# Rounding the last layer's weights to eight bits: earlier loads, additions begun during the softmax, subtractions on VectorE

**Profiler page.** The page is one execution under the profiler, slowest core; times in us unless marked ns, Lnnn a source line. Parts: engine busy times, 40 slices in busy tenths (PEclk is TensorE's granted clock), DMA queues, the critical chain, the costliest instruction groups (busy, mean ns, idle before and its releaser), DMA issues.

```text
span 115.9 us, 1899 instructions; the slowest of 8 cores (113.4 to 115.9 us)
## 1 busy us (share of the span) xinstructions
PE 80.1 (69%) x486; PEld 43.4 (37%) x486; DVE 88.0 (76%) x166; ACT 56.0 (48%) x98; POOL 64.4 (56%) x91
## 2 busy tenths in 40 slices
PE   3939959999999839819619569472029615939970
PEld 1338735433463635412203143150013204829530
DVE  0313456472699998999697999999799997699981
ACT  0975599604592892923977551431603404423110
POOL 6304000003498875995759948937487499599000
PEclk9999995555555555785996785999656995555699
DMA  2999999989600000000000000000000000000002
GB/s 58 197 253 272 354 308 371 325 306 336 235 14 0 0 0 3 0 0 0 0 0 0 3 6 0 0 0 0 0 0 0 0 0 3 0 3 6 3 0 91
DMA packets 2605, 9.11 MB, mean 79 GB/s; under 512 B 417, under 2 KB 1314, under 8 KB 1954
## 3 DMA queue, kind: packets, MB, share of 16 engines
q1 hardware_dynamic: 2160, 8.78, 24.6%
q10 hardware_dynamic: 434, 0.20, 0.6%
HBM read 8.72 MB, written 0.26 MB: 78 GB/s over the span
## 4 chain that ended last, share of the span: by engine, by line
DVE 29%; PE 25%; issue 25%; POOL 6%; ACT 5%; DMA 5%; DVEq 1%; SPq 1%; POOLq 0%; ACTq 0%
DMA ctxT<-in_ctxT 5%; PE bank L538 4%; PE bank L532 3%; PE bank L503 3%; DVE q L1122 3%; DVE late L1251 3%; DVE pparts L1076 3%; PE bank L563 2%; DVE b_hq L1195 2%; PE bank L684 2%; PE bank L561 2%; DVE late L1215 2%; PE bank L625 2%; PE bank L477 2%; DVE pparts L1265 1%
## 5 line engine op out<-in xcount | busy, mean ns | idle before, releaser
L470 PE MATMUL bank<-zeros 128*128 128x512 bf16 x70 | 25.4, 518 | 1.8 <-POOL eps L272 1.8
L319 POOL TENSOR_TENSOR pparts<-probs,pparts 128x512 bf16<-128x512 f32 x4 | 4.9, 1230 | 20.1 <-DVE pparts L1076 20.1
L470 PEld LDWEIGHTS bank<-zeros 128*128 128x128 bf16 x70 | 8.6, 126 | 12.5 <-issue 9.7
L314 POOL TENSOR_TENSOR raw<-raw,q 128x512 f32<-128x512 f32 x8 | 10.4, 1315 | 0.0
L326 POOL TENSOR_TENSOR w<-raw,q 128x512 bf16<-128x512 f32 x8 | 10.4, 1320 | 0.0
L831 ACT ACTIVATE probs<-bank,pad_col 128x512 f32<-128x512 f32 x8 | 5.4, 685 | 7.0 <-PE bank L563 7.0
L684 PE MATMUL bank<-d_xT,w 128*128 128x128 fp8e4 x64 | 7.4, 311 | 1.5 <-ACT d_xT L915 1.5
L684 PEld LDWEIGHTS bank<-d_xT,w 128*128 128x128 bf16 x64 | 6.8, 146 | 2.1 <-issue 2.0
L851 ACT ACTIVATE raw<-raw,winv 128x1024 f32<-128x1024 f32 x6 | 6.7, 1146 | 0.4 <-DVE winv L1105 0.4
L563 PE MATMUL bank<-qT,kT 32*64 32x256 bf16 x32 | 6.7, 416 | 0.0
L653 PE MATMUL bank<-cf,b_c 128*128 128x128 f32 x4 | 1.1, 361 | 7.8 <-DVE b_c L1025 7.8
(11 more groups left out here) (166 smaller groups left out, 208.1 us busy)
## 6 DMA issues: line engine op xcount, KB each, us to landing
raw<-in_w_gating SPq DMA_DIRECT2D x1, 2048.0 KB, 21.2
raw<-in_w_gate SPq DMA_DIRECT2D x1, 1024.0 KB, 9.7
raw<-in_w_up SPq DMA_DIRECT2D x1, 1024.0 KB, 12.3
raw<-in_w_down SPq DMA_DIRECT2D x1, 1024.0 KB, 15.9
raw<-in_w_linear SPq DMA_DIRECT2D x1, 1024.0 KB, 24.6
lnw<-in_ln_w SPq DMA_DIRECT2D x1, 512.0 KB, 25.3
tail<-in_w_tail SPq DMA_DIRECT2D x1, 386.0 KB, 21.6
cb<-in_consts_b SPq DMA_DIRECT2D x1, 384.0 KB, 6.7
```

The source lines that it names most:

```text
L314: G.tensor_tensor(raw8[:, w, part], raw8[:, w, part], magic[w][:, part], ALU.add).then_inc(E["w_add"], 1)
L470: mm(bank[at][:], zeros[:, 0:P], zeros[:], start=True, stop=True)
```

**Timings so far.**

| what | value |
|---|---|
| time, median of 2 executions (from 116.78 to 116.89) | 116.83 us |
| the profiled execution: its own time | 117.39 us |
| the profiled execution: span of the slowest core (113.4 to 115.9 over the cores) | 115.9 us |
| VectorE busy | 88.0 us, 76% |
| TensorE busy | 80.1 us, 69% |
| GpSimd busy | 64.4 us, 56% |
| ScalarE busy | 56.0 us, 48% |
| GpSimd, additions L314, 8 parts with `q3` and 4 with `pparts` | 10.4 us and 4.7 us |
| GpSimd, subtractions L326, 8 parts with `q3` and 4 with `pparts` | 10.4 us and 4.8 us |
| VectorE busy from 75 to 98 us | 21.55 of 23 us |
| VectorE in the chain that ended last | 29% of the span, "issue" 25%, TensorE 25%, GpSimd 6% |

**Reference program.**

```python
x = x + attention(layernorm(x), ctx, ctx, mask)          # stage a
x = x + ternary_ffn(layernorm(x))                        # stage b
x = x + wkv(w, u, layernorm(x), ctx)                     # stage c
x = x + L1_ffn(layernorm(x), w_gating, w_linear)         # stage d

def _qdot(x, w, out_dtype=BF16):
    return jnp.dot(x.astype(E4M3), w.astype(E4M3), preferred_element_type=out_dtype)

def L1_ffn(x, w_gating, w_linear):                       # (2, 256, 1024), (1024, 256)
    gate_value = jax.nn.gelu(_qdot(x, w_gating[0]))
    return _qdot(gate_value * _qdot(x, w_gating[1]), w_linear)
```

**Change tried.**

- `w_gating` is loaded as two transfers. The first goes ahead of the ternary weights and the second between `w_up` and `w_down`.
- `w_powers` and `w_constants` of the weights 0 and 1 stand in VectorE's order during the softmax, those of weight 2 before `w_ternary(2)`. The constants of weight 1 are in `late`, which stage c uses later.
- GpSimd keeps the additions in four parts, placed earlier: six are in its order ahead of the root of stage b's first tile. The last two are during stage c.
- The subtraction is one pass of VectorE over 128x2048 for each weight, in place of four parts of GpSimd.
- `w_add_columns` writes its unread result to `tern`, no longer to `w8`.

```diff
-        w_abs = w8[:, 0, :]
...
-        magic_02 = q3[:].rearrange("p t s a d -> p (t s a d)")
-        magic = (magic_02, d_p.rearrange("p t c n -> p (t c n)"), magic_02)
+        w_own = late[:, 0:HC * D // 2].bitcast(BF16)
+        w_pow = (q3[:].rearrange("p t s a d -> p (t s a d)"), w_own, q3[:].rearrange("p t s a d -> p (t s a d)"))
...
             sp.dma_start(cb[:, B_M2:B_ALL], consts_b[:, B_M2:B_ALL]).then_inc(E["ld_spread"], 16)
+            sp.dma_start(raw8[:, 0, :], w_gating[:, 0:HC * D]).then_inc(E["ld_g8"], 16)
             sp.dma_start(raw[:, 0, :], w_gate).then_inc(E["ld_g"], 16)
             sp.dma_start(raw[:, 1, :], w_up).then_inc(E["ld_u"], 16)
+            sp.dma_start(raw8[:, 1, :], w_gating[:, HC * D:2 * HC * D]).then_inc(E["ld_u8"], 16)
             sp.dma_start(raw[:, 2, :], w_down).then_inc(E["ld_d"], 16)
-            sp.dma_start(raw8[:, 0:2, :].rearrange("p a n -> p (a n)"), w_gating).then_inc(E["ld_g8"], 16)
...
-            def w_take_off(w, h):
-
-                pool.wait_ge(E["w_add"], W_PARTS * w + h + 1)
-                part = slice(h * 512, (h + 1) * 512)
-                G.tensor_tensor(w8[:, w, part], raw8[:, w, part], magic[w][:, part], ALU.subtract).then_inc(E["w_8"], 1)
...
+            w_put_on(0, 0)
+            w_put_on(0, 1)
             a_low(0, 0)
+            w_put_on(0, 2)
             a_low(0, 2)
+            w_put_on(0, 3)
             a_bias(0)
             decays()
             a_low(1, 0)
             a_bias(1)
+            w_put_on(1, 0)
             a_low(1, 2)
-            w_put_on(0, 0)
-            w_put_on(0, 1)
+            w_put_on(1, 1)
             variance(0, "b")
             root(0, "b")
-            w_put_on(0, 2)
-            w_put_on(0, 3)
-            w_take_off(0, 0)
-            w_take_off(0, 1)
-            w_take_off(0, 2)
+            w_put_on(1, 2)
+            w_put_on(1, 3)
             b_scales(0)
             variance(1, "b")
             root(1, "b")
-            w_take_off(0, 3)
...
-            w_put_on(1, 0)
-            w_put_on(1, 1)
-            w_put_on(1, 2)
             b_weigh(1)
...
-            w_put_on(1, 3)
             b_down_scale(1)
             variance(0, "c")
             root(0, "c")
-            w_take_off(1, 0)
-            w_take_off(1, 1)
-            w_take_off(1, 2)
+            w_put_on(2, 0)
+            w_put_on(2, 1)
             c_key_exponent(0)
-            w_put_on(2, 0)
             c_value_in(0)
...
             c_values(0)
-            w_take_off(1, 3)
+            w_put_on(2, 2)
             c_key_exponent(1)
+            w_put_on(2, 3)
             c_value_in(1)
             variance(0, "d")
             root(0, "d")
             c_value_now(1)
             c_values(1)
-            w_put_on(2, 1)
-            w_put_on(2, 2)
             variance(1, "d")
             root(1, "d")
-            w_put_on(2, 3)
-            w_take_off(2, 0)
-            w_take_off(2, 1)
-            w_take_off(2, 2)
-            w_take_off(2, 3)
...
-                A.activation(w_abs, raw[:, w, :], ACT.Abs, accum_out=asum[:, w:w + 1]).then_inc(E["w_abs"], 1)
+                A.activation(tern[:, w, :], raw[:, w, :], ACT.Abs, accum_out=asum[:, w:w + 1]).then_inc(E["w_abs"], 1)
...
+            def w_take_off(w):
+
+                dve.wait_ge(E["w_add"], W_PARTS * (w + 1))
+                V.tensor_tensor(w8[:, w, :], raw8[:, w, :], w_pow[w], ALU.subtract).then_inc(E["w_8"], 1)
...
             a_maxima(0, 3)
             a_maxima(1, 0)
+            w_powers(0)
+            w_constants(0)
             a_spread_maxima(0)
             a_maxima(1, 1)
             a_maxima(1, 2)
             a_maxima(1, 3)
             a_high(0, 0)
+            w_powers(1)
             a_spread_maxima(1)
             a_high(0, 1)
             a_high(0, 2)
             w_means()
+            w_constants(1)
             a_high(0, 3)
             a_low(0, 1)
             a_low(0, 3)
-            w_powers(0)
             a_inverse_sums(0)
             a_high(1, 0)
             a_normalise_heads(0)
             a_high(1, 1)
             a_high(1, 2)
-            w_constants(0)
...
             w_ternary(0)
             b_inverse_scale(0)
-            w_powers(1)
...
-            w_constants(1)
...
             b_gated(0, 1)
             b_integers(1)
+            w_take_off(0)
             b_weigh(0)
...
             b_hidden_integers(0, 1)
+            w_powers(2)
+            w_constants(2)
             w_ternary(2)
...
             normalise(0, "c", c_x)
+            w_take_off(1)
             b_hidden_integers(1, 1)
-            w_powers(2)
             c_exponents(0)
-            w_constants(2)
...
             normalise(0, "d", d_x)
             c_inverse(1)
+            w_take_off(2)
             c_quotient(1)
             c_sum(1)
```

More of the change, by code:

```diff
@@ L195, in build @@
         d_t, d_y = d_p, d_a
-        magic_02 = q3[:].rearrange("p t s a d -> p (t s a d)")
-        magic = (magic_02, d_p.rearrange("p t c n -> p (t c n)"), magic_02)
+        w_own = late[:, 0:HC * D // 2].bitcast(BF16)
+        w_pow = (q3[:].rearrange("p t s a d -> p (t s a d)"), w_own, q3[:].rearrange("p t s a d -> p (t s a d)"))
         d_o = sb("d_o", [P, TILES, D], BF16)
-        names = """ld_id ld_spread ld_x0 ld_x1 ld_kv ld_q ld_ctx ld_cb ld_mask ld_g ld_u ld_d ld_tail ld_lnw ld_g8 ld_l8 stored
+        names = """ld_id ld_spread ld_x0 ld_x1 ld_kv ld_q ld_ctx ld_cb ld_mask ld_g ld_u ld_d ld_tail ld_lnw ld_g8 ld_u8 ld_l8 stored
             p_set p_decay m_set w_abs w_sum w_scale w_inv w_rnd w_int w_tern w_and w_mag w_add w_8
@@ L313, in w_put_on @@
                 part = slice(h * 512, (h + 1) * 512)
-                G.tensor_tensor(raw8[:, w, part], raw8[:, w, part], magic[w][:, part], ALU.add).then_inc(E["w_add"], 1)
+                G.tensor_tensor(raw8[:, w, part], raw8[:, w, part], w_pow[w][:, part], ALU.add).then_inc(E["w_add"], 1)
             def a_low(t, c):
@@ L675, in d_up @@
                     pe.wait_ge(E["d_xTe"], t + 1)
-                    pe.wait_ge(E["w_8"], 2 * W_PARTS)
+                    pe.wait_ge(E["w_8"], 2)
                 if t == 1 and j >= 2:
@@ L693, in d_down @@
                     keep_clock(3, 4)
-                pe.wait_ge(E["w_8"], 3 * W_PARTS)
+                pe.wait_ge(E["w_8"], 3)
                 for c in range(HC):
@@ L840, in w_add_columns @@
                 act.wait_ge(E[loaded], 16)
-                if w:
-                    act.wait_ge(E["w_abs"], w)
-                A.activation(w_abs, raw[:, w, :], ACT.Abs, accum_out=asum[:, w:w + 1]).then_inc(E["w_abs"], 1)
+                A.activation(tern[:, w, :], raw[:, w, :], ACT.Abs, accum_out=asum[:, w:w + 1]).then_inc(E["w_abs"], 1)
             def w_half(buf, w, h):
@@ L1112, in w_powers @@
             def w_powers(w):
-                dve.wait_ge(E["ld_g8" if w < 2 else "ld_l8"], 16)
+                dve.wait_ge(E[("ld_g8", "ld_u8", "ld_l8")[w]], 16)
                 if w == 0:
                     dve.wait_ge(E["a_qT"], TILES)
[L1118 to L1122, removed]
+                elif w == 2:
+                    dve.wait_ge(E["w_8"], 1)
+                V.tensor_scalar(w_pow[w].bitcast(U16), raw8[:, w, :].bitcast(U16).rearrange("p (n two) -> p n two", two=2)[:, :, 1],
                                 0x7F80, None, ALU.bitwise_and).then_inc(E["w_and"], 1)
@@ L1126, in w_constants @@
                 dve.wait_ge(E["w_and"], w + 1)
-                V.tensor_scalar(magic[w], magic[w], 2.0 ** -6, 1.5 * 2.0 ** 20, ALU.max, ALU.mult).then_inc(E["w_mag"], 1)
+                V.tensor_scalar(w_pow[w], w_pow[w], 2.0 ** -6, 1.5 * 2.0 ** 20, ALU.max, ALU.mult).then_inc(E["w_mag"], 1)
+            def w_take_off(w):
+                dve.wait_ge(E["w_add"], W_PARTS * (w + 1))
+                V.tensor_tensor(w8[:, w, :], raw8[:, w, :], w_pow[w], ALU.subtract).then_inc(E["w_8"], 1)
             def b_centre(t):
@@ L1207, in c_exponents @@
                 dve.wait_ge(E["p_decay"], 1)
+                dve.wait_ge(E["w_8"], 2)
                 V.tensor_tensor_scan(c_o[:, t, :, :].rearrange(flat), decay[:].rearrange(flat), c_k[:, t, :, :].rearrange(flat),
@@ L1273, in d_powers @@
                 dve.wait_ge(E["d_a"], 4 * t + D_PARTS[h + 1] // 2)
-                dve.wait_ge(E["w_8"], 2 * W_PARTS)
                 V.tensor_scalar(part_of(d_p, t, h).bitcast(U16), part_of(d_a, t, h).bitcast(U16), 0x7F80, None,
```

**Estimate beforehand.** VectorE was taken to bound the kernel from about 44 us to the end. The terms 6.9 + 0.8 - 3.5 - 5.5 - 1 gave -2.3 us, taken as -1.3 for TensorE waits: 115.5 us, range 113.0 to 118.3 us.

**After the run.** The edit cost 3.1% of the run time.

The changed kernel is slower: a median of 120.19 us (119.7 to 120.97 in 11 runs) against 116.9 us for the kernel before on the same chips; the ratio is 1.0314, with a 95% interval from 1.0270 to 1.0359. The ratios in this document leave out executions that came out slower than the others of the same kernel (over 1.5% above the fastest, or one half of the chip over 1% longer than the other at a lower clock), so they differ a little from the ratio of two medians, which is 1.0281 here. The profiled execution took 120.48 us, with a span of 118.9 us on its slowest core.

What follows compares the result with a forecast made beforehand.

Steps and rivals of the forecast that it cites:

- the subtractions: On VectorE's own path: three added subtractions of about 2.3 us each, 6.9 us in all, scaled from a 128x512 addition of 0.69 us.
- their delay beside GpSimd: On VectorE: the three added subtractions take perhaps 0.8 us more where they run beside GpSimd.
- the relief at the end: At the end: GpSimd's last addition and four subtractions no longer lie beside VectorE's powers, constants and sums; 3.5 us back.
- the relief in the stages b and c: Between 48 and 98 us: some ten VectorE passes delayed beside GpSimd give back about 5.5 us.
- the loads and the moved passes: First exponential moves from 26.2 to about 29 us; powers and constants moved ahead give that back, and about 1 us more.
- waits at the end: At the end: part of the gain turns into waits for TensorE, so -2.3 us on paper is taken as -1.3 us.
- the row that was named: The VectorE row of 0.69 us, called a 128x512 addition, from which about 2.3 us for each subtraction was taken.
- its ten passes: The some ten delayed VectorE passes between 48 and 98 us that were to give back about 5.5 us.
- The case of a slower kernel that the prediction named: Late w_down delays exponentials and weights' means; softmax ends 3 us later, subtractions cost 7.7 against 8 us back: 119.5 us; 0.13.

**Why the prediction was wrong.**

The prediction was 115.5 us, a small gain; the time is 120.19 us, 3.1% slower. Its sum had a term for the subtractions and one for their delay beside GpSimd, one for the relief at the end, one for the relief in the stages b and c, one for the loads and the moved passes, and 1 us added for waits at the end.

**The loads: this is the step that failed, and the main cause of the outcome.** The new order of loads alone, put into the kernel before, made it 2.0% slower (120.46 against 117.83 us). The prediction saw rightly that 2 MB more ahead of `w_down` would put the first exponential at about 29 us. It then held that VectorE would fill part of the hole with the powers and constants that had been moved there, and that moving them out of the stretch behind the softmax would give back what the late start costs, and 1 us more. The hole stayed empty. On the slowest core of the changed kernel the moved passes of weight 0 run from 21.7 to 23.7 us, ahead of it; VectorE then waits 3.67 us for the first exponential:

```profile
21.71 1.23 DVE L1099 TENSOR_SCALAR q<-raw 128x2048 uint16<-128x2048 uint16 x1
23.05 0.69 DVE L1104 TENSOR_SCALAR q<-q 128x2048 bf16<-128x2048 bf16 x1
...
29.95 0.43 DVE L1056 CAST pparts<-probs 128x512 bf16<-128x512 f32 x1 [3.67 <-ACT probs L813]
30.29 1.22 DVE L1099 TENSOR_SCALAR late<-raw 128x2048 uint16<-128x2048 uint16 x1
```

The passes of weight 1 run behind the hole, where VectorE is packed, as weight 0's did before, and so nothing is saved in the softmax. From its first exponential to the first sum of stage a it even takes 18.1 us, where the kernel before takes 16.9 us, and 15.7 us with nothing but the loads changed. Moving weight 1's passes and GpSimd's additions out of the stretch behind the softmax does give back 2.3 us there, but 1.7 us are lost ahead of the first sum of stage a. The changed kernel with half of `w_gating` moved behind `w_down` fell from 1.0314 times the kernel before to 1.0057. So the late `w_down` costs 2.4 to 3 us of the measured time, where the term said 1 us gained.

**The slack was read on the wrong core.** The prediction took 26.2 us as the time of the first exponential, with `w_down` in at 20.9 us: 3.4 us of ScalarE's time free in between. The profiled core was one of two that lagged. On core 0 the exponential came at 23.88 us, right behind the sum of `w_down`. By the medians over the cores the delay is 5.0 us, not 3. The time is that of the slowest core, which hides some of it, as the laggards had 3.4 us to spare for a late load.

**The subtractions: right in size, though not by the row that was named.** They were put at 6.9 us and 0.8 us more beside GpSimd, 7.7 us; their spans sum to 7.74 us. The 2.3 us for each were said to follow from a 128x512 pass of 0.69 us, but four times that is 2.76 us, and no row read then gives 2.3 us; the row taken is also a multiplication (`b_hw<-b_h,lnw`) and no addition. Measured are 2.22 and 2.28 us, and 3.24 us beside GpSimd's additions. The kernel with the passes over 256 of 2048 columns was 5.7 points faster, 6.6 us, of which 5.4 us are in the stretch where the passes stand. They are on VectorE's path at full length.

**The relief in the stages b and c: right in kind, somewhat too large.** It was counted as 5.5 us. With the subtractions back on GpSimd, the stretch from the first sum of stage a to the second of stage c took 53.4 us, and with VectorE's three passes over 256 of 2048 columns, 2.1 us, in their place 51.1 us, which is 49.0 us without those passes: 4.4 to 4.5 us of relief. Some lengthened passes stay as they were, beside GpSimd work that stays: in the changed kernel the first normalising pass of stage c still takes 1.02 us, and `a_x` of the second tile in stage b 1.34 us, both as in the kernel before. The prediction does not name its ten passes, so it stays open whether these were among them.

**The end: right, in part by luck.** 3.5 us were counted there, less 1 us that would turn into waits for TensorE; 2.3 us came. VectorE's passes became faster, and it then waits three times for the GELU of the second tile:

```profile
109.69 0.42 DVE L1248 TENSOR_TENSOR pparts<-bank,pparts 128x256 bf16<-128x256 f32 x1 [0.39 <-ACT pparts L899]
110.55 0.42 DVE L1248 TENSOR_TENSOR pparts<-bank,pparts 128x256 bf16<-128x256 f32 x1 [0.43 <-ACT pparts L899]
111.40 0.42 DVE L1248 TENSOR_TENSOR pparts<-bank,pparts 128x256 bf16<-128x256 f32 x1 [0.43 <-ACT pparts L899]
```

The 32 products that this GELU reads take 3.57 us on a core with a granted clock of 0.50 (1.2 GHz), and 1.95 us where it was 1.00 (2.4 GHz). The core with the full clock throughout gained 3.8 us at the end (14.5 to 10.7), the six with 12.2 us or more gained 2.1 to 2.3 us. So 2.5 us were hit with the clock as it happened to be; at the full clock the term would have been too small. Whether the last subtraction lowers the clock, as TensorE idles 1.7 us for `c_y` behind it, stays open: two cores of eight had the full clock in the changed kernel, six with that pass cut short, but also five in the kernel with all of `w_gating` loaded behind `w_down`, where the pass has its full length.

Put together from the traces, by the medians of the cores: +7.7 us for the subtractions, -4.5 for the relief in the middle, -2.3 at the end, and +4.0 for the loads and the moved passes. The last is +6.3 ahead of the first sum of stage a (4.6 of it in the kernel before with only the loads changed, 1.7 from the moved passes and additions) and -2.3 behind it (the stretch of 55.7 us before is 53.4 us in the changed kernel with the subtractions back on GpSimd). Together that is +4.9 us, of which the slowest core shows 2.9 us, since in the kernel before the slowest core began its exponentials 2 us behind the others. The medians themselves give 4.8 us. The prediction's terms were +7.7, -5.5, -2.5 and -1. Of the 6.2 us between the two sums, 5 us are the step on the loads.

The case of a slower kernel that the prediction named, at 119.5 us, is what happened in kind: a late `w_down` that delays the exponentials, and subtractions at their full 7.7 us. It was given a chance of 13%. Its price is near the measured time partly by luck. It had the softmax end 3 us later, and it ends 4.2 us later on the slowest core (6.3 us by the medians); it had 8 us given back against the subtractions, and the relief measured 6.8 us (4.5 in the stages b and c, 2.3 at the end), with 2.3 us more from the moved passes.

What stays open: the part of the start that the loads do not explain, about 1.7 us by the medians, was not split by a run between the moved passes and GpSimd's additions beside the softmax. That they can hurt is seen in the kernel with all of `w_gating` behind `w_down` and weight 0's passes behind the first exponential, where the exponentials came in time and the first sum of stage a was still 5.3 us late. The rows point to the additions: three casts of the probabilities take 3.53 us beside them in the changed kernel, and 1.89 us in the kernel before with the same late loads. But no run took the additions away alone.

**What to carry to other kernels.**

Two loads of 1 MB put ahead of `w_down` on the one queue moved its arrival from 21.8 to 27.3 us on core 0. Before moving a load ahead, ask of each load behind it which engine waits for it and what stands behind that wait in the engine's order. Here the consumer was a side job, a sum of absolute values, that stood ahead of the softmax only by its place in ScalarE's order. Read slack on several cores, because the profiled one may be the one that has it. And work that is moved into a hole only helps if it runs in the hole: check that its own input lands before the hole, that it stands in the engine's order ahead of the instruction that waits, and that the load which brings its input does not itself make the hole.

**What the runs showed of the hardware that had not been expected.**

- The same 32 products of TensorE took 3.57 or 1.95 us in the same kernel on different cores, at a granted clock of 0.50 or 1.00, and with them the end of the kernel was 12.2 to 12.5 us or 10.7 us long. How many cores had the full clock changed from kernel to kernel, two of eight in the changed one and five of eight with all of `w_gating` loaded behind `w_down`, and no run isolates why.
- Twelve subtractions of 128x512 on GpSimd, 14.1 us of its time, made a packed VectorE about 7.4 us slower (4.5 us in the middle and 2.9 us at the end).
- A VectorE subtraction over only 256 columns took 1.37 us where it met GpSimd's additions, and 0.35 and 0.41 us elsewhere. Over 2048 columns it took 3.24 us at the same place, and 2.22 and 2.28 us elsewhere. The delay was about 1 us for both lengths.
